# Row maxima of two heads made as one pair in a ring of three banks

## What was changed

`find_maxima` makes two neighbouring chunks (two heads in different halves of the array) at once. It waits for the second chunk's bank, which implies the first one's, makes both masks where there are any, and then alternates the matmuls of the two heads; each chunk still signals VectorE by itself. A step now holds one or two pairs, in turn, in place of three chunks. The first pair stands behind both score pairs of the step, the second behind `pv`. VectorE's instructions are the same.

```diff
     def chunks(self, s):
         turn = (s - self.max_join - 1) % NSTEPS
-        return s <= self.max_join, range(NCHUNKS * turn // NSTEPS, NCHUNKS * (turn + 1) // NSTEPS)
+        pairs = NCHUNKS // 2
+        return s <= self.max_join, range(2 * (pairs * turn // NSTEPS), 2 * (pairs * (turn + 1) // NSTEPS))
...
-            def find_max(i, u, r, number, bank):
-                j, masked, width, blocks, starts, _ = CHUNK_LIST[r]
+            def find_maxima(i, u, r, uses):
                 if r == 0:
                     pe.wait_ge(rows.heads_in[u], rows.HEADS_IN * (i // AHEAD + 1))
-                wait_bank(number)
+                wait_bank(uses[1][0])
+                pair = [(*CHUNK_LIST[r + k], bank) for k, (_, bank) in enumerate(uses)]
+                _, masked, width, blocks, starts, _, _ = pair[0]
                 if masked:
...
+                    for *_, bank in pair:
+                        pe.matmul(ps_ring[:, bank, :].rearrange("p (o k) -> p o k", o=len(blocks)), mask[:, 0, :], later,
+                                  start=True, stop=False)
                 for m, (qb, k0) in enumerate(zip(blocks, starts)):
...
-                last.then_inc(ring_made, 1)
+                    for j, *_, bank in pair:
+                        last = pe.matmul(ps_ring[:, bank, m * width:(m + 1) * width],
+                                         rows.query(u, j, MAX_ROWS, slice(qb * P, (qb + 1) * P)),
+                                         rows.key(u, j, MAX_ROWS, slice(k0, k0 + width)), start=not masked,
+                                         stop=not masked or m == len(blocks) - 1)
+                        if m == len(blocks) - 1:
+                            last.then_inc(ring_made, 1)
...
                     qk(i, u, s, 0)
-                    for use in maxima[0:1]:
-                        fill(i, u, use)
                     qk(i, u, s, 1)
-                    for use in maxima[1:2]:
-                        fill(i, u, use)
+                    if maxima:
+                        fill_pair(i, u, maxima[0:2])
                     if s >= LAG:
                         pv(i, u, s - LAG)
                     elif not known(i, 0):
                         pv(i - 1, u - 1, NSTEPS + s - LAG)
-                    for use in uses[len(maxima[:2]):]:
+                    if maxima[2:]:
+                        fill_pair(i, u, maxima[2:4])
+                    for use in uses[len(maxima):]:
                         fill(i, u, use)
```

More of the change, by code:

```diff
@@ L569, in wait_bank @@
                     pe.wait_ge(ring_free, number - RING + 1)
-            def find_max(i, u, r, number, bank):
-                j, masked, width, blocks, starts, _ = CHUNK_LIST[r]
+            def find_maxima(i, u, r, uses):
                 if r == 0:
                     pe.wait_ge(rows.heads_in[u], rows.HEADS_IN * (i // AHEAD + 1))
-                wait_bank(number)
+                wait_bank(uses[1][0])
+                pair = [(*CHUNK_LIST[r + k], bank) for k, (_, bank) in enumerate(uses)]
+                _, masked, width, blocks, starts, _, _ = pair[0]
                 if masked:
                     later = mask[:, 1, :].rearrange("p (o k) -> p o k", o=1).to_broadcast([P, len(blocks), P])
-                    pe.matmul(ps_ring[:, bank, :].rearrange("p (o k) -> p o k", o=len(blocks)), mask[:, 0, :], later, start=True, stop=False)
+                    for *_, bank in pair:
+                        pe.matmul(ps_ring[:, bank, :].rearrange("p (o k) -> p o k", o=len(blocks)), mask[:, 0, :], later,
+                                  start=True, stop=False)
                 for m, (qb, k0) in enumerate(zip(blocks, starts)):
-                    last = pe.matmul(ps_ring[:, bank, m * width:(m + 1) * width], rows.query(u, j, MAX_ROWS, slice(qb * P, (qb + 1) * P)),
-                                     rows.key(u, j, MAX_ROWS, slice(k0, k0 + width)), start=not masked,
-                                     stop=not masked or m == len(blocks) - 1)
-                last.then_inc(ring_made, 1)
+                    for j, *_, bank in pair:
[5 more added lines that the diff above has]
+                            last.then_inc(ring_made, 1)
             def turn_max(i, number, bank):
@@ L625, in fill @@
                 (kind, ahead, which), number, bank = use
-                if kind == "max":
-                    find_max(i + ahead, (u + ahead) % AHEAD, which, number, bank)
-                elif kind == "out":
+                if kind == "out":
                     turn_out(i + ahead, which, number, bank)
@@ L634, in _, with fill_pair @@
             pe.wait_ge(cleared, 1)
-            for r in range(NCHUNKS):
-                find_max(0, 0, r, r, r % RING)
+            for r in range(0, NCHUNKS, 2):
+                find_maxima(0, 0, r, [(r + k, (r + k) % RING) for k in range(2)])
             turn_max(0, NCHUNKS, NCHUNKS % RING)
             pe.wait_ge(rows.const_in[1], rows.CONST_IN[1])
-            for r in range(ring.early):
-                find_max(1, 1, r, NCHUNKS + 1 + r, (NCHUNKS + 1 + r) % RING)
+            for r in range(0, ring.early, 2):
+                find_maxima(1, 1, r, [(NCHUNKS + 1 + r + k, (NCHUNKS + 1 + r + k) % RING) for k in range(2)])
+            def fill_pair(i, u, uses):
+                ahead, which = uses[0][0][1:]
+                find_maxima(i + ahead, (u + ahead) % AHEAD, which, [(number, bank) for _, number, bank in uses])
             def body(i, u):
```

## The program it belongs to

```python
scores = jnp.einsum('bhqd,bhkd->bhqk', q, k) * scale
scores = scores - slopes * rel
scores = jnp.where(causal_mask, jnp.finfo(scores.dtype).min, scores)
weights = jax.nn.softmax(scores, axis=-1)
out = jnp.einsum('bhqk,bhkd->bhqd', weights, v)
```

## Where the time went without the edit

| | before |
|---|---|
| median of 3 runs | 1165.67 us (1165.12 to 1168.48) |
| profiled execution, its own time | 1167.01 us |
| its span | 1165.2 us |
| PE (TensorE) busy | 965.7 us, 83% |
| DVE (VectorE) busy | 834.5 us, 72% |
| ACT (ScalarE) busy | 558.3 us, 48% |
| from 45 to 480 us: PE, DVE, ACT busy | 417.9, 374.9, 264.4 us of 435 |
| granted TensorE clock, 100 to 460 us | 0.98 of full speed |

### Its profile

The page is one execution under the profiler, slowest core; times in us unless marked ns, Lnnn a source line. Parts: engine busy times, 40 slices in busy tenths (PEclk is TensorE's granted clock), DMA queues, the critical chain, the costliest instruction groups (busy, mean ns, idle before and its releaser), DMA issues. The chain is left out here.

```text
span 1165.2 us, 22468 instructions
## 1 busy us (share of the span) xinstructions
PE 965.7 (83%) x6538; PEld 568.9 (49%) x6539; DVE 834.5 (72%) x2110; ACT 558.3 (48%) x861; POOL 314.6 (27%) x448
## 2 busy tenths in 40 slices
PE   6699999899989999983878787878787885389993
PEld 3223333333333333311656676667676664268882
DVE  5788999789878898883456858576676654267774
ACT  5206677567666667781544342424344331154441
POOL 5401222222212222231322413132241410223323
PEclk9658999999989999996899998989999996599997
DMA  4510011101110110505000000010000000412210
GB/s 166 184 54 16 31 34 37 37 21 37 34 39 18 34 38 11 153 1 200 10 10 1 28 1 28 2 27 0 27 19 1 19 10 10 163 33 62 68 48 28
DMA packets 30682, 50.65 MB, mean 43 GB/s; under 512 B 7449, under 2 KB 20249, under 8 KB 30193
## 3 DMA queue, kind: packets, MB, share of 16 engines
q1 hardware_dynamic: 27760, 42.48, 11.4%
q0 software_dynamic: 2816, 6.84, 1.7%
HBM read 33.81 MB, written 15.23 MB: 42 GB/s over the span
## 5 line engine op out<-in xcount | busy, mean ns | idle before, releaser
L707 DVE TENSOR_REDUCE block_max<-ps_ring 128x1 f32<-128x512 f32 (+2 forms) x576 | 363.7, 684 | 53.0 <-PE ps_ring L580 49.7
L693 ACT ACTIVATE probs<-ps_score 128x1024 f32<-128x1024 f32 (+3 forms) x384 | 288.5, 813 | 186.9 <-PE ps_score L596 186.8
L580 PE MATMUL ps_ring<-k_rows,q_rows 51*128 51x128 bf16 (+2 forms) x1280 | 211.4, 281 | 2.4 <-DVE block_max L707 0.7
L561 POOL TENSOR_SCALAR_AFFINE_SELECT probs<-probs 128x256 f32<-128x256 f32 x256 | 105.4, 418 | 368.2 <-ACT probs L693 364.8
L596 PE MATMUL ps_score<-q_rows,k_rows 53*128 53x512 bf16 (+3 forms) x768 | 152.2, 338 | 18.7 <-ACT probs L693 10.5
L580 PEld LDWEIGHTS ps_ring<-k_rows,q_rows 51*128 51x128 bf16 x1280 | 83.8, 99 | 170.8 <-DVE block_max L707 130.3
L612 PE MATMUL ps_out<-probs,v_quad 128*16 128x512 f32 (+3 forms) x1536 | 166.2, 506 | 1.1 <-POOL probs L561 0.5
L1069 PE MATMUL ps_pair<-x_t,upper_parts 128*128 128x512 f32 x288 | 94.1, 422 | 23.0 <-DVE gated L1293 9.3
L1032 POOL TENSOR_TENSOR hid_a<-gated,hid_a 128x512 fp32r<-128x512 f32 x32 | 40.5, 1285 | 178.8 <-ACT hid_a L1182 178.8
L596 PEld LDWEIGHTS ps_score<-q_rows,k_rows 53*128 53x128 bf16 x768 | 50.9, 95 | 56.8 <-ACT probs L693 37.3
L1069 PEld LDWEIGHTS ps_pair<-x_t,upper_parts 128*128 128x128 f32 x288 | 55.9, 199 | 43.6 <-DVE gated L1293 12.2
(11 more groups left out here) (182 smaller groups left out, 1508.0 us busy)
## 6 DMA issues: line engine op xcount, KB each, us to landing
qk_parts<-probs SPq DMA_DIRECT2D x8, 768.0 KB, 5.7
expert_rows<-slots SPq DMA_DIRECT2D x40, 128.5 KB, 2.1
sb_e<-in_e SPq DMA_DIRECT2D x2, 2048.0 KB, 11.3
q_rows<-qk_parts SPq DMA_DIRECT2D x32, 96.0 KB
k_rows<-qk_parts SPq DMA_DIRECT2D x32, 96.0 KB
q_rows<-qk_parts SPq DMA_DIRECT2D x32, 64.0 KB
k_rows<-qk_parts SPq DMA_DIRECT2D x32, 64.0 KB
q_rows<-shift SPq DMA_DIRECT2D x128, 2.0 KB
```

Source lines behind the costliest of these rows:

```text
L561: pool.affine_select(out=tile, in_=tile, compare_op=ALU.is_ge, fill=0.0, base=0, pattern=[[0, 2], [1, P]], channel_multiplier=-1).then_inc ...
L580: last = pe.matmul(ps_ring[:, bank, m * width:(m + 1) * width], rows.query(u, j, MAX_ROWS, slice(qb * P, (qb + 1) * P)), rows.key(u, j, MA ...
L693: act.activation(probs[:, s % (LAG + 1), 2 * pair:2 * pair + 2, span(s):GROUP], ps_score[:, 2 * pair:2 * pair + 2, span(s):GROUP], ACT.Exp ...
L707: dve.tensor_reduce(out, ps_ring[:, bank, :].rearrange("p (m k) -> p m k", k=width), axis=AX.X, op=ALU.max).then_inc(ring_free, 1)
```

## Measured

Slower: a run takes 2.4% more time than it did.

| | before | after |
|---|---|---|
| median | 1166.5 us (4 runs) | 1194.32 us (4 runs, 1194.12 to 1195.18) |
| ratio | 1 | 1.0239 (95% interval 1.0221 to 1.0256) |
| span of the profiled execution | 1165.2 us | 1192.8 us |

What follows compares the result with a forecast made beforehand. The prediction took TensorE, VectorE and the ring of three banks to bind together. Stalls of some 2.2 us and 0.4 us, less about 2 us of idle time, gave net 0.5 us per iteration, 8 us in all: 1174 us (1143 to 1198).

Steps and rivals of the forecast that it cites:

- VectorE sets the pace over long stretches, and shorter matmuls bring little there.: Attention loop: where nine reductions run back to back, 0.61 us each, VectorE sets the pace and nothing is gained.
- near 58 us of TensorE's time: Attention loop: each chunk pair streams about 0.2 us shorter, over 18 pairs and 16 iterations.
- Against it about 2 us of the present idle time goes.: Attention loop: about 2 us of VectorE's 3.7 us idle time per iteration goes, set against the added stalls.
- 0.4 us where a full pv and scores stand between pairs.: Steps of the loop: an added loss of 0.4 us where a full pv and scores stand between chunk pairs.
- The ring's tighter wait, 2.2 us per iteration.: Bank ring: a pair must be made within one reduction, 0.61 us; stalls at four masked and fourteen other pairs, some 2.2 us.
- sixteen like iterations: Whole attention: the net loss of 0.5 us per iteration was taken as 8 us in all.

## Looking back

### Why the prediction was right in direction and wrong in size

The prediction said 1174 us (1143 to 1198) and "slower" at 0.53; measured were 1194.3 us, 27.8 us lost where 8 were forecast. The main cause is the schedule that the pairs brought along, not the pairs: single chunks put into the pairs' places (both score pairs first, two or four chunks to a step) alone took 1188.0 us, 1.75% over the kernel before, out of 2.39%. The pairs themselves, against single chunks in the same places, cost about 6 to 7 us, and with single chunks ahead of the loop and pairs inside it the kernel took 1188.5 us: inside the loop they cost next to nothing. That the direction came out right is thus in good part luck, since the forecast rested on the pairs' wait for two banks of the ring.

- **VectorE sets the pace over long stretches, and shorter matmuls bring little there.** Right. In a plain iteration TensorE's busy time fell from 26.5 to 24.2 us while VectorE's stayed at 24.2 and 24.1 us and the iteration grew from 27.1 to 28.0 us. The pairing had been put at near 58 us of TensorE's time, most of which was not on the path. Alternation is a gain all the same: with both banks waited for but one chunk made after the other, the kernel took 1199.9 us, 5.6 us more than the change, and there only the masked pairs lost their work in both halves at once (1.36 us for a pair in place of 0.94). The Trainium skill, "TensorEngine Tiling (Array Packing)", section "Performance Considerations", says that tiling speeds up TensorE but not the emptying of PSUM, which may become the limit; the trace agrees, by VectorE's unchanged 24.1 us.
- **"Against it about 2 us of the present idle time goes."** This step failed. VectorE's waits for chunks in a plain iteration did not fall from 2.2 us, they grew to 3.2 us. The prediction counted on the shorter matmuls to fill these waits. The runs show what lengthened them: the uneven load alone made them 2.7 us, the first chunk's new position alone 2.4 us, both together 3.5 us with single chunks, 3.7 us with the common wait added, and the alternation took 0.5 us off again. In the new order `pv` (1.05 us) and both score pairs (0.6 us when ScalarE is ready) stand between pairs, while VectorE has two reductions of work, 1.3 us. In the kernel with single chunks in these places VectorE stood 1.04 us behind such a stretch, in the change 0.83 us. The row behind this term was also misread: the 24.1 us of idle time belong to twelve four-block chunks an iteration, of which eight are masked.
- **"0.4 us where a full pv and scores stand between pairs."** The right mechanism, sized too small: the new order and the uneven load together lengthen the plain iteration by 1.3 us (27.1 to 28.4 us, in the slowest of four runs). The load alone cost 0.73%, the position of the first chunk alone 0.58%. How the load acts stays open: with it score weight loads waited 56.5 us for ScalarE in 360 us of the loop, against 16.0 us before, while moving the first chunk alone left that at 19.3 us, but part of such waiting lies under other matmuls.
- **The ring's tighter wait, 2.2 us per iteration.** A real cost but no 2.2 us: with the common wait added to single chunks in the same places, the plain iteration went from 28.4 to 28.7 us, and the time by 11.9 us, over a third of that ahead of the second iteration. That over half of it lies with the masked pairs, as forecast, is not shown: with the masked chunks alone made singly, the kernel became slower than the change, 1198.5 us, but they had lost their alternation too.
- **What was left out.** The sum took sixteen like iterations. Ahead of the loop nothing else fills TensorE's waits: up to the end of the first iteration 7.3 us were lost. With single chunks ahead of the loop and pairs inside it the kernel took 5.8 us less than the change.

The clock adds to it. In the change three iterations took 29.6 us in place of 28.0, and in the first of these the granted clock went from full to 1.2 GHz and back (columns: stretch, length, busy time of PE, PEld, DVE, ACT and POOL, then the granted clock, 1.00 being 2.4 GHz):

```profile
184.00:188.00 4.00, 2.74 (x38) 1.08 (x38) 3.70 (x7) 3.35 (x6) 1.77 (x6) 0.95 0.25 82
188.00:190.00 2.00, 2.00 (x20) 0.49 (x16) 0.83 (x3) 0.66 (x2) 0.40 (x2) 0.50 0.18 72
190.00:192.00 2.00, 2.00 (x16) 0.53 (x8) 1.59 (x3) 0.00 (x0) 0.65 (x2) 0.74 0.28 84
```

Ahead of the fall TensorE was busy 2.74 of 4 us, against 24.2 of 28.0 us in a plain iteration. Over the profiles of all eight kernels the twelve iterations of 29.5 to 30.1 us had a mean clock of 0.94 and the other plain ones 1.00, so the extra time, 1.6 us in the change, goes with the fall; the kernel before had no such iteration. The Trainium skill, "TensorE: Matmul & The Clock Gate", Part 1, says that the throttled clock is the default and activity releases it; the trace agrees only in part, for in the kernel before the clock stayed at 1.2 GHz from 45 to 72 us with TensorE busy 24.65 of the 27 us. That TensorE's lower activity caused the three longer iterations, about 5 us, was not tested by a run of its own. Nor was it tried whether pairs placed between the two score pairs would keep the gain without the loss.

### What to carry to other kernels

When work is moved in an engine's list to make it shorter, count what its consumer sees: the longest stretch between two deliveries, not the sum of busy time. In this ring of three, one wait for two banks cost 11.9 us, and two or four chunks to a step in place of three cost 0.73% with every chunk unchanged: where the producer has other long work in its list, look first for small even deliveries. And try the new order with the old instructions first: here that alone would have shown 21 of 28 us.

### What the runs showed of the hardware

Matmuls in different halves of the array ran at once in the kernel before already, without any pairing, and not in the order of the list:

```profile
275.66 0.39 PE L580 MATMUL ps_ring<-k_rows,q_rows 51*128 51x512 bf16 x1
275.67 0.60 PE L596 MATMUL ps_score<-q_rows,k_rows 53*128 53x512 bf16 x2
...
276.11 0.38 PE L596 MATMUL ps_score<-q_rows,k_rows 53*128 53x512 bf16 x2
```

The two scores at 276.11 us are a pair, one head in each half, and take 0.38 us together, as long as the one chunk (0.39). The score that starts 0.01 us behind the chunk at 275.66 us is the second of its pair, by the semaphore that it signals; the first, listed between the two and in the same half as the chunk, starts 0.22 us later, at 275.89 us. Likewise the eight matmuls of a pair of chunks without a mask took 0.41 us with the four of one half listed ahead of the others, and 0.40 us when alternated by hand.

So part of what the change was to win by alternating two heads was in the old order already, where a single chunk stood between the score pairs; alternating by hand shortened the masked pairs, where a mask matmul over all 128 rows stands between the two chunks' scores (0.94 us in place of 1.36). And the granted clock fell inside the loop though no gap between matmuls in the four microseconds before was longer than 0.6 us.
